# A fused graph and expert network: residual adds moved to VectorE and a new order inside a step

## Chip, cores and metric

One core of one Trainium2 chip runs the whole program. The metric is device time in microseconds (us) of one execution, lower is better; the times shown are medians over several runs.

## What is computed

64 graphs of 256 nodes with 256 features pass two layers. Each layer is a graph convolution and a mixture of experts, both on layer-normalised rows and both added to their input:

```python
x = x + relu(D^-1/2 adj D^-1/2 (LN(x) W + b))                  # layer 0, convolution
x = x + shared(LN(x)) + sum_top2 softmax(top gates) * expert   # layer 0, 4 small experts, dense
x = x + relu(D'^-1/2 (adj + I) D'^-1/2 (LN(x) W + b))          # layer 1, convolution
x = x + t + sum_top2 weight * (gelu(t w1[e] + b1[e]) w2[e] + b2[e])   # layer 1, 8 experts, t = LN(x), routed
```

All matrix products keep fp32 accuracy: each operand is split into a high and a low part, and three products are summed (`mm3`, L1249 to L1251).

## The kernel before

The program has two stages. The **graph stage** does both convolutions and the four small experts, and scatters normalised rows to the experts of layer 1. The **expert stage** gathers these rows and does the eight large experts. The change touches the graph stage only.

The graph stage works on pairs of graphs (512 rows, four tiles of 128). There are 32 pairs and 35 **steps**. A step works on four pairs at once, each at another part of its way: `a` = the newest pair (part A: T0, first convolution M0), `b` = one step older (part B: gates, shared layer S1 and S2, experts E1, EP, gated output O1), `c` = two steps older (part C: T1, second and last convolution M1), `d` = three older (part D: routing, place in the expert's list). Each step also begins the next pair (`nxt`): statistics 0, transposes of its rows xT0 and of its adjacency AT. Steps 4 to 27 are six turns of a loop over four steps; the rest is written out. Steps 3 to 30 have all parts.

Each engine has a list of its own, written by hand in a function `step`, and runs it strictly in order; semaphores order the engines against each other. Nothing else sets the order. The eight PSUM banks go round by the table `JOBS`: jobs with the same bank follow each other, and a job's first matmul waits until the job before it in that bank has been read out (`free`). Bank 7 serves, in this order, GL, S2, EP0, CBT, EP1 and O1g0; banks 0 and 1 serve xT0, AT, T0 and M0; bank 4 serves xT2k0, T1g0 and M1g0, bank 5 xT2k1, T1g1 and M1g1; G0 and O1g1 share bank 2.

What the prediction's steps touch:

- A result that goes into a product is first copied by ScalarE (its high part: `high`, L480; `high_scaled`, L487), and VectorE then writes the low part (`low`, L704 and L706; `low_scaled`, L713) and frees the bank.
- A convolution's result is scaled and rectified by ScalarE (`conv_out`, L500) into xnA or xnY. **GpSimd** adds that to x (`residual`, L1171), 128x512 twice per convolution. Then VectorE takes statistics (`stats`, L719 to L728: statistics 1 after M0, 3 after M1), GpSimd the power -1/2 (`power`, L1161, L1163), and ScalarE writes the normalised rows (`norm`, L507): xnA for statistics 0, xnB for 1, xnY for 2, and the payload for 3.
- The chain of small VectorE operations on gates and router (`choices`, L767 to L879) is a generator: between larger work, `go()` runs it to its next yield. It makes cb (L842 to L846). TensorE turns cb (job CBT, L1420), ScalarE copies it to cbT (L598), TensorE spreads it over rows (jobs G0 and G1, L1432), VectorE multiplies that by the experts' output ef (L974), ScalarE copies the high part gh (L610), VectorE writes the low part gl (L978), and O1 (L1445 and on) uses both. EP1 is the second half of the experts' second layer; ScalarE makes ef's second half from it (L493).
- TensorE's order in a full step ends with: E1e3, POS, M1g0, CBT, M1g1, EP1, G0, G1, xT0, O1 (first half), AT, O1 (second half).
- In the last step VectorE first clears b2r (L915) and makes two low parts of the large experts' weights (`weights_low`, L909). b2r takes over memory of the graph stage.

Of the kernel before, what the change touches and what calls it, by code (L numbers as in the profile page):

```python
# [8 lines left out]
fp32 = mybir.dt.float32  # L9
# [7 lines left out]
P = 128  # L17
# [76 lines left out]
def build(nc, a, out):  # L94
# [5 lines left out]
    with ctx:  # L100
# [138 lines left out]
        x1_ready, x3_ready = sem("x1_ready"), sem("x3_ready")  # L239
# [230 lines left out]
        def _(act):  # L470
# [70 lines left out]
            def step(k):  # L541
# [30 lines left out]
                if A:  # L572
                    for q in range(2):
                        conv_out(f"M0g{q}", a, xnA, q, dsc[slot(a)][:, 0, :])
# [24 lines left out]
                if C_:  # L599
                    for q in range(2):  # L600
                        conv_out(f"M1g{q}", c, xnY, q, dsc[slot(c)][:, 2, :])
                    if k[1] == 0 and k[2] == STEPS - 2:
                        weights_high(0)
                        weights_high(1)
                if B:
                    expert_out(1, b)
                    for i in range(2):

                        act.wait_ge(gated, val(b, 2, i + 1))
                        nc.scalar.activation(gh[:, i, :], ps[BANK[f"G{i}"]][:, :], ACT.Copy).then_inc(gh_ready, 1)  # L610
                if starts(k):
                    lead_rows(nxt)
                if A:
                    norm(a, "1", x[slot(a)], xnB)
# [81 lines left out]
        def _(dve):  # L696
# [12 lines left out]
            def low_scaled(job, n, dst, hi, gph, d):  # L709
# [5 lines left out]
                ins.then_inc(bank_free[BANK[job]], 1)  # L715

# [31 lines left out]
            def choices(b, d, B, D_):  # L748
# [101 lines left out]
                yield  # L850
# [60 lines left out]
            def step(k):  # L911
                a, b, c, d, nxt = k, ago(k, 1), ago(k, 2), ago(k, 3), ago(k, -1)
                A, B, C_, D_ = active(a), active(b), active(c), active(d)
                if k[1] == 0 and k[2] == STEPS - 1:
                    V.memset(b2r[:, :].bitcast(fp32), 0.0).then_inc(b2_clear, 1)  # L915
# [26 lines left out]
                for i in range(2):  # L942
                    if B:
                        low(f"E1e{i}", b, hl[:, 2 + i, :], hh[:, 2 + i, :].bitcast(fp32), ALU.max)
                    go()
# [4 lines left out]
                if B:  # L950
                    low("S2", b, s2l[:, :], s2h[:, :].bitcast(fp32), ALU.max)
                go()
# [8 lines left out]
                go()  # L961
                for _ in chain:
                    pass
                if A:
# [183 lines left out]
        def _(pool):  # L1148
# [16 lines left out]
            def residual(n, name, add, ready):  # L1165

                for q in range(2):
                    job = f"{name}g{q}"
                    pool.wait_ge(bank_free[BANK[job]], val(n, USES[BANK[job]], USE[job] + 1))
                    half = lambda b: b[:, 2 * q:2 * q + 2, :].rearrange("p a b -> p (a b)")  # L1170
                    G.tensor_tensor(half(x[slot(n)]), half(x[slot(n)]), half(add), ALU.add).then_inc(ready, 1)  # L1171

# [394 lines left out]
```

## Time and profile before

| | |
|---|---|
| median of three runs | 2080.88 us (2078.77 to 2082.82) |
| the profiled execution | 2082.34 us |
| its span, first to last instruction | 2080.1 us |
| TensorE busy | 1940.8 us, 93% of the span |
| VectorE busy | 1375.2 us, 66% |
| ScalarE busy | 1253.7 us, 60% |
| GpSimd busy | 961.6 us, 46% |
| granted TensorE clock, mean over the span | 0.976 |

The graph stage takes about three quarters of the span. A busy share is a mean over the whole span; what a term of the change is worth has to be read from one step, in the order of time. In the rows below, times are us from the span's start, a number in brackets is the idle time of that engine before the row, and the name behind the arrow is what ended it. PE is TensorE, DVE VectorE, ACT ScalarE, POOL GpSimd. A granted clock of 1.00 is 2.4 GHz, and 0.50 is 1.2 GHz.

### The profile page before, as it was taken

The numbers are of one execution on the slowest core, as the hardware profiler recorded it, in microseconds if no ns is written. First come the engines' busy times: TensorE is split into PE (matmuls) and PEld (weight loads), VectorE is DVE, ScalarE is ACT, GpSimd is POOL, SyncE is SP. The second block draws the span as 40 slices with busy tenths as digits, with TensorE's granted clock in tenths as the row PEclk, the third lists the DMA queues.
The fourth block names the chain that finished last, engine by engine and source line by source line (L and its number), as shares of the span: only waits on it lengthen the run. The fifth ranks groups of instructions, "written<-read, shape, count | busy, mean of one in ns | idle before, by whom it ended". The sixth has DMA issues, their size and how long they took to land. (4 is left out here: it accounts for less than half of the span.)

```text
span 2080.1 us, 46413 instructions
## 1 busy us (share of the span) xinstructions
PE 1940.8 (93%) x14153; PEld 1796.4 (86%) x14154; DVE 1375.2 (66%) x4575; ACT 1253.7 (60%) x2743; POOL 961.6 (46%) x926
## 2 busy tenths in 40 slices
PE   2899999999999999999999999998599999999997
PEld 2789888889899888888889988986399999999997
DVE  5567787777777787777877778756755555433332
ACT  3566666656676666666666666644256656555564
POOL 2124443443445444444434544343344444677777
PEclk9899999999999999999999999998599999999999
DMA  5101112111121111111111111003343434677775
GB/s 152 31 21 42 42 42 63 55 50 42 43 65 60 43 42 42 64 59 45 42 43 67 57 42 42 32 32 112 93 124 122 130 120 134 135 125 127 125 129 73
DMA packets 125382, 151.38 MB, mean 73 GB/s; under 512 B 17986, under 2 KB 112752, under 8 KB 125171
## 3 DMA queue, kind: packets, MB, share of 16 engines
q1 hardware_dynamic: 84902, 79.92, 13.9%
q0 software_dynamic: 38720, 67.82, 13.4%
q8 instruction: 104, 1.70, 0.3%
q10 hardware_dynamic: 1552, 1.09, 0.2%
q14 instruction: 104, 0.85, 0.1%
HBM read 76.70 MB, written 74.15 MB: 73 GB/s over the span
## 5 line engine op out<-in xcount | busy, mean ns | idle before, releaser
L1161 POOL TENSOR_TENSOR rs<-vp,minus_half 128x4 f32<-128x4 f32 (+1 forms) x128 | 174.8, 1365 | 680.2 <-DVE vp L728 575.0
L1186 POOL DMA_INDIRECT routed<-pay,idx x248 | 240.7, 970 | 87.9 <-issue 87.9
L1221 POOL DMA_INDIRECT out<-ysb,isel x136 | 211.0, 1552 | 69.2 <-issue 52.7
L1114 DVE TENSOR_TENSOR hTl<-bank,hTh 128x512 fp32r<-128x512 f32 x136 | 94.1, 692 | 199.1 <-ACT hTh L663 199.1
L1218 POOL DMA_INDIRECT out<-ysb,isel x136 | 133.9, 985 | 172.4 <-DVE ysb L1124 147.6
L663 ACT ACTIVATE hTh<-bank 128x512 fp32r<-128x512 f32 x136 | 81.3, 598 | 218.3 <-PE bank L1469 218.3
L706 DVE SCALAR_TENSOR_TENSOR hl<-bank,hh 128x512 fp32r<-128x512 f32 x192 | 128.1, 680 | 123.4 <-ACT hh L480 121.4
L719 DVE BATCH_NORM_STATS2 st<-x 128x6 f32<-128x256 f32 x512 | 177.4, 408 | 3.0 <-DMA x<-in_x 1.7
L1249 PE MATMUL bank<-w1h,gTh 128*128 x544 | 166.4, 306 | 1.2 <-DVE gTl L1108 0.7
L1108 DVE SCALAR_TENSOR_TENSOR gTl<-bank,gTh 128x512 fp32r<-128x512 f32 x136 | 94.0, 691 | 98.1 <-ACT gTh L653 97.1
L1251 PE MATMUL bank<-w1h,gTl 128*128 x544 | 154.9, 285 | 0.0
L1250 PE MATMUL bank<-w1l,gTh 128*128 x544 | 154.7, 284 | 0.0
L480 ACT ACTIVATE hh<-bank 128x512 fp32r<-128x512 f32 x192 | 111.4, 594 | 71.2 <-PE bank L1251 71.0
L1249 PE MATMUL bank<-w1h,hTh 128*128 x544 | 153.9, 283 | 0.0
L1250 PE MATMUL bank<-w1l,hTh 128*128 x544 | 153.8, 283 | 0.0
L1251 PE MATMUL bank<-w1h,hTl 128*128 x544 | 153.6, 282 | 0.0
L1249 PE MATMUL bank<-xThB,w0h 128*128 128x512 f32 x384 | 152.8, 398 | 0.0
L1250 PE MATMUL bank<-xTlB,w0h 128*128 128x512 f32 x384 | 152.5, 397 | 0.0
L1251 PE MATMUL bank<-xThB,w0l 128*128 128x512 f32 x384 | 152.2, 396 | 0.0
L1171 POOL TENSOR_TENSOR x<-x,xnA 128x512 f32<-128x512 f32 x64 | 81.5, 1300 | 65.6 <-ACT xnA L500 65.0
L1249 PEld LDWEIGHTS bank<-w1h,gTh 128*128 128x128 f32 x544 | 104.8, 193 | 3.2 <-issue 2.7
L1250 PEld LDWEIGHTS bank<-w1l,gTh 128*128 128x128 f32 x544 | 105.1, 193 | 0.0
(262 smaller groups left out, 6988.9 us busy)
## 6 DMA issues: line engine op xcount, KB each, us to landing
g<-routed SPq DMA_DIRECT2D x272, 130.5 KB, 2.3
adj<-in_adj SPq DMA_DIRECT2D x31, 512.0 KB, 4.7
x<-in_x SPq DMA_DIRECT2D x31, 512.0 KB, 4.0
out<-ysb,isel POOLq DMA_INDIRECT x272, 3.6
routed<-cst SPq DMA_DIRECT2D x32, 130.5 KB, 3.4
routed<-pay,idx POOLq DMA_INDIRECT x256, 3.9
w1l<-in_w SPq DMA_DIRECT2D x16, 256.0 KB, 6.2
adj<-in_adj ACTq DMA_DIRECT2D x1, 512.0 KB, 5.3
```

The source lines that it names most:

```text
L480: nc.scalar.activation(dst, ps[BANK[job]][:, :], func).then_inc(hi_done[BANK[job]], 1)
L706: ins = V.scalar_tensor_tensor(out=dst, in0=bank[:, :], scalar=0.0, in1=hi, op0=op, op1=ALU.subtract)
L719: ins = V.bn_stats(st[q][:, t, :], src[:, t, :])
L1108: V.scalar_tensor_tensor(out=gTl[v][:, :], in0=ps[v][:, :], scalar=LIFT, in1=gTh[v][:, :].bitcast(fp32), op0=ALU.add, op1=ALU.subtract)\
L1114: V.tensor_tensor(hTl[v][:, :], ps[4 + v][:, :], hTh[v][:, :].bitcast(fp32), ALU.subtract).then_inc(hT_lo, 1)
L1161: G.tensor_tensor(rs[q][:, 0:cols], vp[q][:, 0:cols], minus_half[:, 0:cols], ALU.pow).then_inc(pow_ready[q], 1)
L1186: G.indirect_dma_start(out=routed[i], out_offset=bass.IndirectOffsetOnAxis(ap=idx[s][:, i, t:t + 1], axis=0), in_=pay[s][:, t, :], in_offs ...
L1218: G.indirect_dma_start(out=out, out_offset=at, in_=ysb[q][:, i, :], in_offset=None, bounds_check=TOK - 1, oob_is_err=False).then_inc(retur ...
L1221: G.indirect_dma_start(out=out, out_offset=at, in_=ysb[q][:, i, :], in_offset=None, bounds_check=TOK - 1, oob_is_err=False, compute_op=ALU ...
L1249: mm(o, left[0], right[0], start=start, stop=False)
L1250: mm(o, left[0], right[1], start=False, stop=False)
L1251: return mm(o, left[1], right[0], start=False, stop=stop)
```

## The change

1. `conv_out` writes its scaled result back into the bank. VectorE adds it to x from there (new `residual`) and frees the bank; `summed` waits for its own adds ahead of the statistics. GpSimd's `residual` is gone, and `power` for statistics 1 now stands ahead of the one for statistics 0.
2. VectorE: M0's adds and statistics 1 move forward, to either side of the low of E1e0; statistics 0 move behind the low of S2. M1's adds stand around the lows of xT0, ahead of statistics 3.
3. ScalarE: the normalised rows xnB move forward, ahead of the second exponential; M1g1's `conv_out` moves behind the copies gh.
4. TensorE: M1g1 moves behind G0 and G1; O1 is done graph by graph.
5. The chain gets a named yield, "gates". In the last step VectorE waits for all of GpSimd's factors of statistics 3 before it clears b2r.

```diff
@@ scalar
-            def conv_out(job, n, dst, gph, d):
+            def conv_out(name, n, gph, d):
+                job = f"{name}g{gph}"
                 full(job, n)
                 for i in range(2):
+                    half = ps[BANK[job]][:, i * D:(i + 1) * D]
                     t = 2 * gph + i
-                    ins = nc.scalar.activation(dst[:, t, :], ps[BANK[job]][:, i * D:(i + 1) * D], ACT.Relu, scale=d[:, t:t + 1])
-                ins.then_inc(bank_free[BANK[job]], 1)
+                    ins = nc.scalar.activation(half, half, ACT.Relu, scale=d[:, t:t + 1])
+                ins.then_inc(conv_scaled[name], 1)
...
                     high("S2", b, s2h[:, :], ACT.Relu)
+                if A:
+                    norm(a, "1", x[slot(a)], xnB)
...
                 if C_:
-                    for q in range(2):
-                        conv_out(f"M1g{q}", c, xnY, q, dsc[slot(c)][:, 2, :])
...
+                    conv_out("M1", c, 0, dsc[slot(c)][:, 2, :])
                 if B:
                     expert_out(1, b)
...
+                if C_:
+                    conv_out("M1", c, 1, dsc[slot(c)][:, 2, :])
...
@@ vector
+            def residual(n, name, q):
+                job = f"{name}g{q}"
+                dve.wait_ge(conv_scaled[name], val(n, 2, q + 1))
+                half = x[slot(n)][:, 2 * q:2 * q + 2, :].rearrange("p a b -> p (a b)")
+                V.tensor_tensor(half, half, ps[BANK[job]][:, :], ALU.add).then_inc(bank_free[BANK[job]], 1)
...
-                yield
+                yield "gates"
...
                 if k[1] == 0 and k[2] == STEPS - 1:
+                    dve.wait_ge(rstd_ready["3"], PAIRS)
                     V.memset(b2r[:, :].bitcast(fp32), 0.0).then_inc(b2_clear, 1)
...
-                go()
-                for _ in chain:
-                    pass
-                if A:
-                    dve.wait_ge(x1_ready, val(a, 2, 2))
-                    stats(a, "1", x[slot(a)])
-                if starts(k):
-                    scales(nxt)
+                for mark in chain:
+                    if mark == "gates":
+                        break
...
+                if C_:
+                    residual(c, "M1", 0)
                 if starts(k):
                     lead_rows(nxt)
+                    scales(nxt)
                 if C_:
-                    dve.wait_ge(x3_ready, val(c, 2, 2))
+                    residual(c, "M1", 1)
+                for _ in chain:
+                    pass
+                if C_:
+                    summed(c, "M1")
                     stats(c, "3", x[slot(c)])
...
@@ tensor
-                if C_:
-                    conv(c, slot(c), "M1", ThY, TlY, True, (1,))
...
+                if C_:
+                    conv(c, slot(c), "M1", ThY, TlY, True, (1,))
...
+                    def gated_out(q):
+                        free(f"O1g{q}", b)
+                        for i in range(2):
...
+                            mm(o, cbT[:, cols], o_bias[:, :], start=True, stop=False)
+                            mm3(o, (s2h[:, cols], s2l[:, cols]), W("sW3", 0, D), False, False)
+                            for e in range(2):
+                                if q == 0 and i == 0:
+                                    read_out(f"G{e}", b)
...
+                    gated_out(0)
+                    if starts(k):
+                        lead_adj(nxt)
+                    gated_out(1)
```

Where rows move, as the lists of the two programs have it. First TensorE around CBT in a full step, before; bank 4 is M1g0, bank 5 M1g1, and the cst,cb rows are CBT:

```order
L1293 MATMUL bank4<-TlY,id_r 128x256
L1420 MATMUL bank7<-cst,cb 16x128 [waits bank_free7,cb_ready]
L1420 MATMUL bank7<-cst,cb 16x128 x3
L1249 MATMUL bank5<-ThY,ATh_1 128x256 [waits bank_free5]
L1250 MATMUL bank5<-TlY,ATh_1 128x256
L1251 MATMUL bank5<-ThY,ATl_1 128x256
L1249 MATMUL bank5<-ThY,ATh_1 128x256
```

and now:

```order
L1309 MATMUL bank4<-TlY,id_r 128x256
L1436 MATMUL bank7<-cst,cb 16x128 [waits bank_free7,cb_ready]
L1436 MATMUL bank7<-cst,cb 16x128 x3
L1265 MATMUL bank7<-hh,w0h 128x512 [waits bank_free7,bank_free3,bank_free2]
L1266 MATMUL bank7<-hl,w0h 128x512
L1267 MATMUL bank7<-hh,w0l 128x512
L1265 MATMUL bank7<-hh,w0h 128x512
L1266 MATMUL bank7<-hl,w0h 128x512
L1267 MATMUL bank7<-hh,w0l 128x512
L1444 MATMUL bank2<-cbT,sel_r 128x512 [waits bank_free2,bank_free7]
L1444 MATMUL bank3<-cbT,sel_r 128x512 [waits bank_free3]
```

Behind CBT now stands EP1 (the six hh, hl rows), which waits for the same bank 7 that CBT has just filled; G0 and G1 follow, and M1g1 comes only then.

Second, VectorE from the low of E1e0 (hl from bank 2) on, before; st0 are statistics 0 of the next pair:

```order
L706 SCALAR_TENSOR_TENSOR hl<-bank2,hh 128x512
L807 TENSOR_REDUCE cs_b<-ch_r1 128x8
L810 TENSOR_REDUCE cs_s<-ch_ex 128x8
L706 SCALAR_TENSOR_TENSOR hl<-bank3,hh 128x512
L813 TENSOR_TENSOR ch_oh2<-ch_r1,cs_b 128x64
L814 RECIPROCAL cs_rs<-cs_s 128x8
L719 BN_STATS st0<-x_0 128x6 x4
L724 BN_AGGR mv0<-st0 128x2 x4
L727 TENSOR_SCALAR vp0<-mv0 128x4
L728 TENSOR_SCALAR vp0<-mv0 128x4
L733 TENSOR_SCALAR dz<-deg 128x4
L735 TENSOR_TENSOR vp0<-deg,dz 128x4
```

and now, from the two adds of M0 (banks 0 and 1) on:

```order
L725 TENSOR_TENSOR x_3<-x_3,bank0 128x512
L725 TENSOR_TENSOR x_3<-x_3,bank1 128x512
L709 SCALAR_TENSOR_TENSOR hl<-bank2,hh 128x512
L823 TENSOR_REDUCE cs_b<-ch_r1 128x8
L826 TENSOR_REDUCE cs_s<-ch_ex 128x8
L735 BN_STATS st1<-x_3 128x6 x4
L740 BN_AGGR mv1<-st1 128x2 x4
L743 TENSOR_SCALAR vp1<-mv1 128x4
L744 TENSOR_SCALAR vp1<-mv1 128x4
L709 SCALAR_TENSOR_TENSOR hl<-bank3,hh 128x512
L829 TENSOR_TENSOR ch_oh2<-ch_r1,cs_b 128x64
L830 RECIPROCAL cs_rs<-cs_s 128x8
```

The adds and statistics 1 (st1) have come into this place, and statistics 0 have left it.

Third, VectorE at the gated products (L974 before, L994 now; idx_f and idx are the end of the chain), before:

```order
L877 TENSOR_REDUCE idx_f<-rt_q2 128x4
L879 CAST idx_0<-idx_f 128x8
L719 BN_STATS st1<-x_3 128x6 x4
L724 BN_AGGR mv1<-st1 128x2 x4
L727 TENSOR_SCALAR vp1<-mv1 128x4
L728 TENSOR_SCALAR vp1<-mv1 128x4
L742 TENSOR_TENSOR dsc_0<-rs0,nz 128x4
L743 COPY dsc_0<-rs0 128x4
L744 TENSOR_TENSOR dsc_0<-rs0,mask_cols 128x4
L974 TENSOR_TENSOR bank2<-bank2,ef 128x512
L974 TENSOR_TENSOR bank3<-bank3,ef 128x512
L978 TENSOR_TENSOR hl<-bank2,hh 128x512
```

and now:

```order
L893 TENSOR_REDUCE idx_f<-rt_q2 128x4
L895 CAST idx_0<-idx_f 128x8
L994 TENSOR_TENSOR bank2<-bank2,ef 128x512
L994 TENSOR_TENSOR bank3<-bank3,ef 128x512
L998 TENSOR_TENSOR hl<-bank2,hh 128x512
L998 TENSOR_TENSOR hl<-bank3,hh 128x512
L725 TENSOR_TENSOR x_1<-x_1,bank4 128x512
L707 TENSOR_TENSOR xTlA<-bank0,xThA 128x512
L707 TENSOR_TENSOR xTlA<-bank1,xThA 128x512
L758 TENSOR_TENSOR dsc_0<-rs0,nz 128x4
L759 COPY dsc_0<-rs0 128x4
L760 TENSOR_TENSOR dsc_0<-rs0,mask_cols 128x4
```

The end of the chain still stands ahead of the gated products; statistics 1 have gone from between them, and an add of M1 (bank 4) has come in behind the lows gl.

## Rows read from the trace of the kernel before

**Rows 1.** window of the full steps: width, busy us by engine, clock, DMA, GB/s.

```profile
139.00:1345.00 1206.00, 1172.39 (x8330) 1072.25 (x8329) 921.65 (x3424) 786.69 (x1794) 522.75 (x553) 1.00 0.15 49
```

**Rows 2.** waits of TensorE, whole span: us in total, times, longest.

```profile
PE bank L1445 <- DVE hl L978: 22.1, 32, 0.9
...
PE bank L1274 <- issue: 7.8, 5, 1.8
...
PE bank L1249 <- DVE s2l L706: 5.4, 5, 1.6
PE bank L1420 <- DVE cb L846: 3.6, 10, 1.6
```

**Rows 3.** timeline of TensorE, one full step: start, us, ..., [idle before <-releaser].

```profile
685.73 0.60 PE L1420 MATMUL bank<-cst,cb 128*16 128x128 f32 x4
686.09 0.36 PE L1249 MATMUL bank<-ThY,ATh 128*128 128x256 f32 x1
...
690.71 0.37 PE L1445 MATMUL bank<-o_bias,cbT 128*128 128x256 f32 x1
...
692.14 0.39 PE L1445 MATMUL bank<-o_bias,cbT 128*128 128x256 f32 x1 [0.70 <-DVE hl L978]
...
694.93 0.37 PE L1445 MATMUL bank<-o_bias,cbT 128*128 128x256 f32 x1
...
695.48 0.28 PE L1445 MATMUL bank<-o_bias,cbT 128*128 128x256 f32 x1
```

**Rows 4.** timeline of ScalarE, the same step.

```profile
686.37 0.59 ACT L598 ACTIVATE cbT<-bank 16x512 fp32r<-16x512 f32 x1
```

**Rows 5.** timeline of TensorE in step 1, which has no last convolution.

```profile
87.39 0.61 PE L1420 MATMUL bank<-cst,cb 128*16 128x128 f32 x4 [1.57 <-DVE cb L846]
89.03 0.52 PE L1249 MATMUL bank<-hh,w0h 128*128 128x512 f32 x1 [1.03 <-ACT cbT L598]
```

**Rows 6.** timeline of VectorE, the same full step as Rows 3.

```profile
673.05 0.23 DVE L802 TENSOR_TENSOR ch_r<-ch_r,cs_m 128x64 f32<-128x64 f32 x1
...
674.86 0.69 DVE L706 SCALAR_TENSOR_TENSOR hl<-bank,hh 128x512 fp32r<-128x512 f32 x1 [0.47 <-ACT hh L480]
675.47 1.19 DVE L813 TENSOR_TENSOR ch_oh<-ch_r,cs_b 128x64 f32<-128x64 f32 x1
...
681.55 0.88 DVE L713 SCALAR_TENSOR_TENSOR TlY<-bank,dsc,ThY 128x256 fp32r<-128x256 f32 x2 [1.03 <-ACT ThY L487]
...
685.39 0.17 DVE L846 TENSOR_TENSOR cb<-ch_c,cb 128x16 fp32r<-128x16 f32 x1
...
687.56 1.41 DVE L719 BATCH_NORM_STATS2 st<-x 128x6 f32<-128x256 f32 x4
...
689.61 0.16 DVE L728 TENSOR_SCALAR vp<-mv 128x4 f32<-128x4 f32 x1
...
697.22 1.29 DVE L991 TENSOR_TENSOR x<-x,bank 128x512 f32<-128x512 f32 x2
```

**Rows 7.** timeline of GpSimd, the same step.

```profile
674.01 2.55 POOL L1171 TENSOR_TENSOR x<-x,xnA 128x512 f32<-128x512 f32 x2
```

**Rows 8.** groups of ScalarE by line and form: busy us, mean ns, idle before.

```profile
L671 ACT ACTIVATE bank<-bank,g 128x256 f32<-128x256 f32 x136 | 67.3, 536 | 0.0
...
L500 ACT ACTIVATE xnY<-bank,dsc 128x256 f32<-128x256 f32 x128 | 52.8, 461 | 20.8 <-PE bank L1293 20.8
```

**Rows 9.** group of GpSimd by line and form (columns as in Rows 8).

```profile
L1161 POOL TENSOR_TENSOR rs<-vp,minus_half 128x4 f32<-128x4 f32 x96 | 101.2, 1054 | 575.0 <-DVE vp L728 575.0
```

**Rows 10.** timeline of the last step, three engines.

```profile
1454.53 5.10 POOL L1161 TENSOR_TENSOR rs<-vp,minus_half 128x4 f32<-128x4 f32 x1 [2.74 <-DVE vp L728]
...
1461.08 2.07 ACT L507 ACTIVATE pay<-x,rs 128x256 f32<-128x256 f32 x4 [7.08 <-POOL rs L1163]
...
1470.43 0.19 DVE L777 COPY ch_lg<-bank 128x32 f32<-128x32 f32 x1 [9.50 <-PE bank L1383]
```

**Rows 11.** window of a stretch at the lower clock (columns as in Rows 1).

```profile
89.32:92.73 3.41, 3.41 (x10) 2.60 (x9) 0.93 (x6) 0.69 (x1) 1.21 (x2) 0.50 0.02 5
```

More of the change, by code:

```diff
@@ L238, in build @@
         scale_ready = sem("scale_ready")
-        x1_ready, x3_ready = sem("x1_ready"), sem("x3_ready")
+        conv_scaled = {n: sem("conv_scaled" + n) for n in ("M0", "M1")}
         shift_ready, exp_ready, diff_ready, exp2_ready, cb_ready = (sem(s) for s in ("shift_ready", "exp_ready", "diff_ready", "exp2_ready", "cb_ready"))
@@ L610, in step @@
                         nc.scalar.activation(gh[:, i, :], ps[BANK[f"G{i}"]][:, :], ACT.Copy).then_inc(gh_ready, 1)
+                if C_:
+                    conv_out("M1", c, 1, dsc[slot(c)][:, 2, :])
+                if k[1] == 0 and k[2] == STEPS - 2:
+                    weights_high(0)
+                    weights_high(1)
                 if starts(k):
                     lead_rows(nxt)
-                if A:
-                    norm(a, "1", x[slot(a)], xnB)
                 if starts(k):
@@ L715, in low_scaled, with summed @@
                 ins.then_inc(bank_free[BANK[job]], 1)
+            def residual(n, name, q):
[3 more added lines that the diff above has]
+                V.tensor_tensor(half, half, ps[BANK[job]][:, :], ALU.add).then_inc(bank_free[BANK[job]], 1)
+            def summed(n, name):
+                for q in range(2):
+                    job = f"{name}g{q}"
+                    dve.wait_ge(bank_free[BANK[job]], val(n, USES[BANK[job]], USE[job] + 1))
             def stats(n, q, src):
@@ L941, in step @@
                     go()
-                for i in range(2):
-                    if B:
-                        low(f"E1e{i}", b, hl[:, 2 + i, :], hh[:, 2 + i, :].bitcast(fp32), ALU.max)
-                    go()
+                if A:
+                    for q in range(2):
+                        residual(a, "M0", q)
+                if B:
+                    low("E1e0", b, hl[:, 2, :], hh[:, 2, :].bitcast(fp32), ALU.max)
+                go()
+                if A:
+                    summed(a, "M0")
+                    stats(a, "1", x[slot(a)])
+                if B:
+                    low("E1e1", b, hl[:, 3, :], hh[:, 3, :].bitcast(fp32), ALU.max)
+                go()
+                if B:
+                    low("S2", b, s2l[:, :], s2h[:, :].bitcast(fp32), ALU.max)
+                go()
                 if starts(k):
@@ L1163, in power @@
                 G.tensor_tensor(rs[q][:, 12:16], vp[q][:, 12:16], rs[q][:, 0:T], ALU.mult).then_inc(rstd_ready[q], 1)
[L1165 to L1171, printed above, removed]
             def send(n):
@@ L1198, in step @@
                 if A:
[L1199 removed]
+                    power(a, "1", T)
                 if starts(k):
                     power(nxt, "0", 12)
[L1202 to L1203 removed]
                 if C_:
[L1205 removed]
                     power(c, "3", T)
@@ L1421, in step @@
                     filled(job, ins)
-                if C_:
-                    conv(c, slot(c), "M1", ThY, TlY, True, (1,))
-                if k[1] == 0 and k[2] == STEPS - 2:
-                    expert_sums(0, 1)
                 if B:
@@ L1432, in step @@
                         filled(job, mm(ps[BANK[job]][:, :], sel_r[:, i * P:(i + 1) * P], cbT[:, :], start=True, stop=True))
+                if C_:
+                    conv(c, slot(c), "M1", ThY, TlY, True, (1,))
+                if k[1] == 0 and k[2] == STEPS - 2:
+                    expert_sums(0, 1)
                 if starts(k):
@@ L1437, in step @@
                 if B:
-                    for i in range(2):
-                        if i == 1 and starts(k):
-                            lead_adj(nxt)
-                        parts = [(q, ps[BANK[f"O1g{q}"]][:, i * D:(i + 1) * D], slice((2 * q + i) * P, (2 * q + i + 1) * P)) for q in range(2)]
-                        for q, o, cols in parts:
-                            if i == 0:
-                                free(f"O1g{q}", b)
+                    def gated_out(q):
+                        free(f"O1g{q}", b)
+                        for i in range(2):
+                            o, cols = ps[BANK[f"O1g{q}"]][:, i * D:(i + 1) * D], slice((2 * q + i) * P, (2 * q + i + 1) * P)
                             mm(o, cbT[:, cols], o_bias[:, :], start=True, stop=False)
                             mm3(o, (s2h[:, cols], s2l[:, cols]), W("sW3", 0, D), False, False)
-                        for e in range(2):
-                            if i == 0:
-                                read_out(f"G{e}", b)
-                            for q, o, cols in parts:
+                            for e in range(2):
+                                if q == 0 and i == 0:
+                                    read_out(f"G{e}", b)
                                 ins = mm3(o, (gh[:, e, cols], gl[:, e, cols]), W("eW3", e * D, D), False, e == 1)
-                                if e == 1 and i == 1:
-                                    filled(f"O1g{q}", ins)
+                        filled(f"O1g{q}", ins)
+                    gated_out(0)
+                    if starts(k):
+                        lead_adj(nxt)
+                    gated_out(1)
             pe.wait_ge(misc, 16)
```

14 lines of the change are left out of this document (1 added, 13 removed).

## The prediction

> **What bounds the kernel now.** Read the window of the full steps first [rows 1]. Of its 1206 us TensorE is busy 1172, at the full granted clock, VectorE 922, ScalarE 787, GpSimd 523. So a step of the graph stage lasts as long as TensorE's own instruction list plus the few waits in it, and the table of TensorE's waits is read next [rows 2]. It shows how little can be won there: 22.1 us before the first matmul of the gated output (L1445), once in each of the 32 steps that have it, 5.4 us on the low half of S2, 3.6 us on the gate table cb, and 7.8 us of loop turns that no engine is named for. Then one full step is read in order of time [rows 3 to 7]; each term below comes from there.
>
> **The change, part by part, for one full step.**
>
> *The wait before O1 goes: -0.88 us.* The same four matmuls stand twice in O1. Undisturbed they take 0.55 us (694.93 to 695.48); with the wait for gl between them it is 1.43 (690.71 to 692.14) [rows 3]. After the change the second half of the last convolution, the sixteen matmuls that now begin at 686.09, lies between the gated products and O1, nearly 2 us in which VectorE and ScalarE finish gh and gl. I cost that wait at nothing afterwards; its cover is that convolution half, and if the cover were gone the 0.88 would stay.
>
> *EP1 now waits for a copy: +0.92 us.* CBT and EP1 share bank 7, so EP1 must wait until ScalarE has copied cbT out of it. Before, the convolution half covered this: it starts 0.36 us after CBT does [rows 3]. Now EP1 stands in its place. The copy starts 0.64 us after CBT's start and takes 0.59 [rows 4], and with 0.05 for the semaphore EP1 starts 1.28 us after CBT's start, not 0.36. Step 1 of the kernel before has just this order, since it has no last convolution yet, and there EP1 waits 1.03 us and starts 1.64 us after CBT [rows 5]. So the bounds are 0.92 and 1.28; I take 0.92, as in step 1 ScalarE was still busy with another row.
>
> *CBT itself comes later: +0.95 us.* CBT waits for cb, which VectorE makes at the end of its chain of small operations; ten of 32 steps already wait for it [rows 2], so there is no slack. The change puts two adds and statistics 1 in front of cb. An add from a bank in this form takes 0.65 (1.29 for two), the statistics 2.1 (687.56 to 689.61 and its end) [rows 6]: 3.4 us in all. Three things are given back. L813 took 1.19 us, where the same shape took 0.23 at 673.05, and it ended at 676.66, just as GpSimd's pair of adds did (674.01 and 2.55) [rows 6, 7]; without those adds I take the 0.96 as gone. Two waits of VectorE, 0.47 for hh and 1.03 for ThY, are filled with work [rows 6]. That leaves 3.4 - 2.46 = 0.95 late. The bounds are 0, if an earlier wait of VectorE also gives way, and 3.4, if nothing does.
>
> *Statistics 3 come later: +0.5 us.* Their two adds, 1.3 us, now stand in VectorE's own list, one on either side of the lows of xT0, and the second waits for a convolution half that runs after the gated products. GpSimd's factors, the rows for the payload and with them the first transposes of the next step follow. Between nothing and 1.3 us I take 0.5: the convolution half has also moved about 2 us of TensorE's work, less the 0.88, into the time between EP1 and the next step.
>
> *Work that is moved and hidden.* Statistics 0 of the next pair now come behind S2's low. GpSimd's factors and the normalised rows then end about when CBT does, and cbT's copy stands behind those rows on ScalarE; later statistics would show there at once. The normalisation for xnB, 2 us on ScalarE, moves into an idle stretch before the second exponential; ThY is late by it, but VectorE is then at statistics 0. GpSimd loses 5 us a step and none of it was on the path. SP issues the same loads against the same semaphores.
>
> *The scaled convolution is written back in place.* The nearest row for a bank-to-bank form is L671, 536 ns, against 461 for today's form into SBUF [rows 8]. L671 also takes a bias, so I take 461 and keep 75 ns for the range; two pairs of these lie on the path, 0.3 us a step, some 9 us in all. By the Trainium skill, ScalarE: Activation LUTs, section Step-by-step: what each stage is for, a bank is the faster destination for ScalarE; by that the sum would be up to 9 us smaller instead, and the row speaks against it.
>
> *The sum of the step.* -0.88 + 0.92 + 0.95 + 0.5 = +1.49 us. Steps 2 to 30 are 29: +43 us.
>
> **The ends.** In seven of these steps a loop turn holds TensorE for about 1.6 us (7.8 in five) [rows 2]; VectorE catches up by about half of it, -5. In step 0 the statistics for the next pair now come behind two adds and statistics 1, with 1.3 + 2.1 + 2.5 us where GpSimd's adds took 2.55: +3.4. In the last step the change makes VectorE wait, before it clears b2r and subtracts the weights, for GpSimd's last factors. Before, these ran together: that power took 5.10 us, against a mean of 1.05 [rows 9, 10], while VectorE worked until 1460.93, 9.50 before its next row. Alone it should take 1.05, and ScalarE's row at 1461.08, for which the whole chain to the expert stage waits, comes 4.1 earlier; what VectorE puts off fits into those 9.50. One add instead of GpSimd's is worth another 0.6 there. The clock: after the waits of 1.57 and 1.03 in step 1 it stood at 1.2 GHz for 3.41 us [rows 5, 11], which costs half of that, 1.7. Two waits of this kind now come in every step, though shorter; I allow three such stretches, +5.
>
> Total: 43 - 5 + 3.4 - 4.1 - 0.6 + 5 = +42. The profiled execution took 2082.34 us, with 2.2 around its span of 2080.1; that makes 2124. It lies 1.5 above the median of the runs, so I forecast **2123 us**, 2.0% slower.
>
> **The rivals.**
>
> *The clock gives way in every step.* For: the only place in the kernel before with CBT's wait and EP1's wait in a row has the lower clock right after it [rows 5, 11]. Against: there the two sum to 2.6 us, here to about 1.9, and the waits of 0.7 in each step have never cost it [rows 1, 3]. Price: 28 steps at 1.7 are +48 where I have +5: 2166 us.
>
> *cb comes in time: the other side.* If VectorE's waits absorb all of the 3.4 us, the step pays 0.92 - 0.88, +1.2 in all, and statistics 3 are on time. Then the edges decide: -4.1 - 0.6 + 3.4, and the waits for S2's low and cb, 5.4 and 3.6, go too: -9, 2072 us. For: VectorE is busy 922 of 1206 us. Against: CBT waits for it already. It decides at about 0.3 us a step: with less lateness than that the kernel is faster.
>
> *Half of it.* With cb 0.4 late and statistics 3 on time a step costs 0.45: 13 us over the 29 steps, and 2088 us with the ends.
>
> *The change does not do all it says.* The mark "gates" is meant to let the gated products go ahead of the rest of the chain. The twelfth call of go() already takes that mark, and the listing of VectorE's order shows the rest of the chain in front of them as before. It costs nothing: the rest, 685.39 to 687.56 [rows 6], ends before G can be full.
>
> **How the numbers follow.** Around the forecast, 2100 to 2145, with either value of the in-place write: 0.60. The clock, 2145 to 2175: 0.20. Half of it and less, to 2085: 0.08. Within 0.2% of 2080.88, which is about what a measurement can tell from no change: 0.05. cb in time: 0.07. The range from 2088 to 2168 leaves out the other side, no change, and the far end of the clock's case. Faster 0.07, same 0.05, slower 0.88.
>
> **What would show it.** O1's first matmuls without a wait on gl. EP1 waiting for cbT in every full step, by 0.6 to 1.0, and CBT for cb by about 0.8 in place of 22.1 us for gl. A step of about 43.8 us from one adj transpose to the next. L813's successor at 0.2 us. The last power at about 1 us. I am wrong if CBT's waits stay near 3.6 us in total, if the clock leaves 1.00 in the full steps, or if a wait appears that is not named here.

## The result, and the profile after

The changed kernel takes 2121.64 us (median of four runs, 2120.19 to 2124.76) against 2081.85 for the kernel before in the same runs: 1.0194 times as long, with a 95% interval of 1.0176 to 1.0212. Its profiled execution took 2121.35 us, with a span of 2119.5.

TensorE's waits over the whole span, as in [rows 2]:

```profile
PE bank L1265 <- ACT cbT L602: 25.9, 32, 1.8
PE bank L1436 <- DVE cb L862: 15.2, 31, 2.2
...
PE bank L1290 <- issue: 7.2, 4, 1.9
...
PE bank L1290 <- DVE ATl L707: 2.7, 3, 1.4
```

O1's 22.1 us behind gl are gone, and so are the 5.4 behind S2's low. EP1 now waits 25.9 us for cbT, CBT 15.2 for cb instead of 3.6. In these rows that is some 10 us more (AT's low had 2.0 before); the kernel is 40 us slower. The table leaves out short gaps, so a step is read by the starts of its rows. TensorE, one full step:

```profile
579.15 0.60 PE L1436 MATMUL bank<-cst,cb 128*16 128x128 f32 x4 [0.40 <-DVE cb L862]
580.52 0.47 PE L1265 MATMUL bank<-hh,w0h 128*128 128x512 f32 x1 [0.77 <-ACT cbT L602]
...
584.34 1.03 PE L1277 MATMUL bank<-cst,xnA 128*128 128x128 f32 x8
585.13 0.36 PE L1458 MATMUL bank<-o_bias,cbT 128*128 128x256 f32 x1
586.40 0.28 PE L1458 MATMUL bank<-o_bias,cbT 128*128 128x256 f32 x1
...
587.58 1.04 PE L1346 MATMUL bank<-cst,adj 128*128 128x128 f32 x8
...
590.96 0.39 PE L1290 MATMUL bank<-brow,ones_r 128*128 128x256 f32 x1
...
592.75 1.09 PE L1277 MATMUL bank<-cst,xnB 128*128 128x128 f32 x8
593.98 0.65 PE L1277 MATMUL bank<-cst,pay 128*128 128x128 f32 x4
```

EP1 starts 1.37 us behind CBT (it was the convolution half, 0.36 behind, in [rows 3]). O1 now does a tile's ten matmuls in a row, and its second tile starts 1.27 behind the first without a wait. Then comes something that no wait of the table shows: from the adj transposes to T0's first row it is 3.38 us, from there to the xnB rows 1.79, and from these to the payload's 1.23. The kernel before, an ordinary step, has 3.23, 1.64 and 0.87:

```profile
651.82 1.03 PE L1330 MATMUL bank<-cst,adj 128*128 128x128 f32 x8
...
655.05 0.28 PE L1274 MATMUL bank<-brow,ones_r 128*128 128x256 f32 x1
...
656.69 1.03 PE L1261 MATMUL bank<-cst,xnB 128*128 128x128 f32 x8
657.56 0.60 PE L1261 MATMUL bank<-cst,pay 128*128 128x128 f32 x4
```

VectorE, in the step of the change that was just shown, says why T0 is late:

```profile
582.51 1.30 DVE L994 TENSOR_TENSOR bank<-bank,ef 128x512 f32<-128x512 f32 x2 [1.33 <-PE bank L1444]
583.87 1.29 DVE L998 TENSOR_TENSOR hl<-bank,hh 128x512 fp32r<-128x512 f32 x2
585.08 0.68 DVE L725 TENSOR_TENSOR x<-x,bank 128x512 f32<-128x512 f32 x1
585.90 1.29 DVE L707 TENSOR_TENSOR xTlA<-bank,xThA 128x512 fp32r<-128x512 f32 x2
...
587.32 0.68 DVE L725 TENSOR_TENSOR x<-x,bank 128x512 f32<-128x512 f32 x1
588.10 1.41 DVE L735 BATCH_NORM_STATS2 st<-x 128x6 f32<-128x256 f32 x4
...
590.15 0.16 DVE L744 TENSOR_SCALAR vp<-mv 128x4 f32<-128x4 f32 x1
590.23 1.28 DVE L707 TENSOR_TENSOR ATl<-bank,ATh 128x512 fp32r<-128x512 f32 x2
```

T0 needs bank 0, and the first of the two lows of AT frees it at about 590.87 (half of 1.28 behind 590.23); T0 starts at 590.96. From the gated products to these lows VectorE takes 7.72 us without a pause worth naming. In the kernel before:

```profile
392.15 1.30 DVE L974 TENSOR_TENSOR bank<-bank,ef 128x512 f32<-128x512 f32 x2
...
398.03 1.28 DVE L704 TENSOR_TENSOR ATl<-bank,ATh 128x512 fp32r<-128x512 f32 x2
```

There it was 5.88. The change put two adds (1.36) and the three small rows of `scales` (0.2) into this stretch; with short pauses it is 1.84 us longer. The payload's transposes are late by the same adds on another way, since the factors of statistics 3 start behind the row at 590.15:

```profile
590.39 1.01 POOL L1188 TENSOR_TENSOR rs<-vp,minus_half 128x4 f32<-128x4 f32 x1 [12.62 <-DVE vp L744]
591.77 2.08 ACT L509 ACTIVATE pay<-x,rs 128x256 f32<-128x256 f32 x4 [2.47 <-POOL rs L1190]
```

ScalarE's last payload row ends at 593.85, and the transposes start at 593.98.

To compare kernels, each of the steps was cut at four starts in TensorE's list. The table has the medians over the 29 steps from 2 to 30, in us; "adj to GL" is called the head of a step below:

| | adj to GL | GL to M1g0 | M1g0 to CBT | CBT to xT0 | xT0 to adj | step |
|---|---|---|---|---|---|---|
| before | 8.30 | 23.66 | 1.98 | 4.19 | 4.17 | 42.31 |
| the change | 9.15 | 23.60 | 2.56 | 5.22 | 3.24 | 43.79 |
| the last step's wait alone | 8.30 | 23.67 | 1.98 | 4.19 | 4.17 | 42.31 |
| half back | 9.64 | 23.63 | 2.56 | 4.19 | 4.40 | 44.43 |
| statistics 1 back | 9.35 | 23.63 | 1.98 | 5.21 | 3.24 | 43.40 |
| adds alone | 9.68 | 23.64 | 1.98 | 4.19 | 5.18 | 44.73 |
| half split | 9.66 | 23.61 | 2.55 | 4.27 | 3.45 | 43.56 |
| add in the wait | 9.21 | 23.64 | 2.54 | 5.23 | 3.24 | 43.87 |
| mark works | 11.95 | 23.64 | 2.52 | 5.23 | 3.24 | 46.58 |
| four edits in before | 10.96 | 24.11 | 2.33 | 4.26 | 3.24 | 44.43 |
| M1 by GpSimd | 8.38 | 23.65 | 2.54 | 5.23 | 3.24 | 43.01 |
| M1 by GpSimd, split | 8.88 | 23.61 | 2.56 | 4.27 | 3.45 | 42.78 |
| M0 and tail | 8.29 | 23.66 | 1.98 | 4.19 | 4.16 | 42.27 |
| the same, padded | 8.30 | 23.72 | 1.99 | 4.20 | 4.16 | 42.38 |

### The profile page after: what moved, and what is told of

Same layout as the page of the kernel before. It is cut to its first block and busy times, and to the rows that moved or that the text cites. A ratio compares the mean times of both kernels' runs of the same rounds, so it can differ in the third digit from the quotient of the medians.

```text
span 2119.5 us, 46459 instructions
## 1 busy us (share of the span) xinstructions
PE 1965.2 (93%) x14153; PEld 1803.3 (85%) x14154; DVE 1401.6 (66%) x4703; ACT 1252.4 (59%) x2743; POOL 799.6 (38%) x798
## 5 line engine op out<-in xcount | busy, mean ns | idle before, releaser
L1188 POOL TENSOR_TENSOR rs<-vp,minus_half 128x4 f32<-128x4 f32 (+1 forms) x128 | 170.3, 1330 | 968.4 <-DVE vp L744 862.4
L1205 POOL DMA_INDIRECT routed<-pay,idx x248 | 245.5, 990 | 88.4 <-issue 88.4
L509 ACT ACTIVATE xnB<-x,rs 128x256 f32<-128x256 f32 x128 | 66.6, 591 | 87.8 <-POOL rs L1190 87.8
L509 ACT ACTIVATE pay<-x,rs 128x256 f32<-128x256 f32 x128 | 66.5, 591 | 82.1 <-POOL rs L1190 82.1
L502 ACT ACTIVATE bank<-bank,dsc 128x256 f32<-128x256 f32 x256 | 101.8, 434 | 15.4 <-PE bank L1267 7.2
```

The lines of the kernel that those rows point to most:

```text
L509: ins = nc.scalar.activation(dst[:, t, 0:D], src[:, t, :], ACT.Identity, scale=rs[q][:, t:t + 1], bias=rs[q][:, 12 + t:13 + t])
L1188: G.tensor_tensor(rs[q][:, 0:cols], vp[q][:, 0:cols], minus_half[:, 0:cols], ALU.pow).then_inc(pow_ready[q], 1)
L1205: G.indirect_dma_start(out=routed[i], out_offset=bass.IndirectOffsetOnAxis(ap=idx[s][:, i, t:t + 1], axis=0), in_=pay[s][:, t, :], in_offs ...
```

## The experiments

Ratios are to the kernel before, run beside each; tables of waits are of the stretch 400:1350.

### Half back

```diff
@@ tensor: conv M1g1 again between CBT and EP1
+                if C_:
+                    conv(c, slot(c), "M1", ThY, TlY, True, (1,))
                 if B:
                     experts_mid(b, 1)
@@ scalar: both conv_out of M1 together again
```

> The change, with M1g1 put back between CBT and EP1 on TensorE and next to M1g0's scaling on ScalarE; O1 stays graph by graph. In the profile of the change a step is 1.47 us longer than before, by starts in TensorE's list: CBT later 0.58, EP1 behind CBT 1.03, the products at the head of the step (behind statistics 3) 0.86, O1 shorter 0.94. If these are separate terms, as forecast: EP1's wait for cbT falls from 0.78 us to 0 (-1.03), the statistics 3 are on time again (-0.86), and O1's wait for gl comes back, now on the low of G1 in its fifth matmul, about 1.4; together -0.5 a step, 2107 us. Rival, the adds on VectorE are what costs, not the order on TensorE: EP1's wait only moves to the next matmul that uses cbT, O1's wait comes on top, and the time is 2121 to 2148 us.

Measured: 2136.74 us, 1.0278 (1.0261 to 1.0295), slower than the change. EP1's wait is gone, O1's is back (+1.16), and the head of the step, forecast to be on time again, is 0.49 later than in the change:

```profile
PE bank L1289 <- DVE ATl L706: 15.0, 21, 1.8
PE bank L1264 <- DVE hl L997: 13.7, 21, 0.7
PE bank L1435 <- DVE cb L861: 9.1, 22, 0.5
```

So EP1's wait is not a price of its own that undoing the order returns: with G some 0.9 us later, VectorE's list behind G ends later as well, and T0 waits for AT's low (15.0 us in 21 steps).

### Statistics 1 back

```diff
@@ vector
-                    summed(a, "M0")
-                    stats(a, "1", x[slot(a)])
...
                     if mark == "gates":
                         break
+                if A:
+                    summed(a, "M0")
+                    stats(a, "1", x[slot(a)])
@@ scalar: the rows xnB again behind lead_rows; gpsimd: power "0" again ahead of power "1"
```

> The change, with M0's adds where it puts them, but statistics 1 behind cb again, the rows xnB behind the lows of xT0 and GpSimd's powers in the old order. As forecast, the work ahead of cb is what makes CBT late: with 2.1 us less of it CBT waits no more (0.43 us to 0), so -0.58 a step, and statistics 0 come earlier as well, so that EP1 starts 1.28 us behind CBT and not 1.39: together about -20, 2101 us. Rival: VectorE's old waits (0.47 and 1.03) come back and take the 2.1 again, CBT stays late, 2121 us. A third: statistics 1 now stand between cb and the gated products, gl comes later than M1g1 covers, and a wait of O1 for gl of up to 0.7 us takes the gain back, 2115 to 2125 us.

Measured: 2104.78 us, 1.0124 (1.0104 to 1.0144). CBT's 0.58 is gone to the hundredth, with M0's two adds still ahead of cb: the adds cost CBT nothing, the statistics all of it. EP1 starts 1.37 behind CBT as in the change, though statistics 0 now end 1.4 us earlier against CBT: EP1 is held by the order of CBT, copy, EP1 and not by the rows xnA. O1 does not wait (3.24), against the third guess, but 0.20 of the gain is lost at the head.

### The last step's wait alone, in the kernel before

```diff
+                    dve.wait_ge(rstd_ready["3"], PAIRS)
                     V.memset(b2r[:, :].bitcast(fp32), 0.0).then_inc(b2_clear, 1)
```

> The kernel before with one edit, the wait of VectorE for GpSimd's last factors ahead of clearing b2r. As forecast, the power 5.10 us falls to about 1.05 and the expert stage begins 4.1 us earlier: 2077 us. Rival: GpSimd is held by VectorE's clearing and subtracting all the same, now in the scatters that follow (in the profile of the change the first scatter of the last step took 4.74 us), and the end of the stage waits for those: 2081 us.

Measured: 2075.33 us, 0.9972 (0.9958 to 0.9985). GpSimd in the last step, where [rows 10] have 5.10 for the power:

```profile
1453.27 1.04 POOL L1162 TENSOR_TENSOR rs<-vp,minus_half 128x4 f32<-128x4 f32 x1 [2.74 <-DVE vp L728]
1454.39 0.20 POOL L1164 TENSOR_TENSOR rs<-vp,rs 128x4 f32<-128x4 f32 x1
1455.15 4.74 POOL L1187 DMA_INDIRECT routed<-pay,idx  x1 [0.56 <-issue]
1460.19 1.83 POOL L1187 DMA_INDIRECT routed<-pay,idx  x1 [0.30 <-issue]
1462.33 0.96 POOL L1187 DMA_INDIRECT routed<-pay,idx  x1 [0.30 <-issue]
```

Both theories saw something: GpSimd is still held while VectorE clears and subtracts, but in two scatters (4.74 and 1.83 against 0.96) that nothing waits for in time, and the 4.1 us are won: from the last adj to TensorE's first row of the expert stage it is 148.7 us, before 155.1.

### The adds alone, in the kernel before

```diff
@@ vector, ahead of statistics 1 and, likewise, of statistics 3
-                    dve.wait_ge(x1_ready, val(a, 2, 2))
+                    for q in range(2):
+                        residual(a, "M0", q)
+                    summed(a, "M0")
@@ scalar: conv_out in place, as in the change; gpsimd: its residual is gone
```

> The kernel before with VectorE's adds from the bank and the scaling in place alone; each pair of adds stands right ahead of its statistics, and every other order is that of before. As forecast, adds cost where they stand ahead of something that is waited for: M0's pair, 1.3 us, stands ahead of the gated products, less the 0.96 that VectorE's small operation gets back when GpSimd adds no more; so O1's wait for gl grows by about 0.34 us a step, +10, 2091 us. CBT does not wait more than before (3.6 us in total or less), and statistics 3 come some 0.6 us earlier. Rival one, VectorE has the time: no change, 2079 to 2083 us. Rival two, VectorE's extra 2.6 us a step are on the path: +38 to +75, 2119 to 2156 us.

Measured: 2146.30 us, 1.0324 (1.0307 to 1.0342), the dearest of the single parts.

```profile
PE bank L1453 <- DVE hl L995: 36.8, 21, 2.0
PE bank L1282 <- DVE ATl L706: 14.3, 17, 2.0
```

O1's wait for gl grows from 0.70 to 1.75 us a step, and T0 waits for AT's low. Of the 2.6 us that four adds take, 2.42 show in the step (44.73 against 42.31). That is the second rival. VectorE is idle for a quarter of the full steps, 922 of 1206 us busy [rows 1], but from cb to AT's low it has no pause above 0.15 us in the kernel before.

### Half split

```diff
+                if C_:
+                    conv(c, slot(c), "M1", ThY, TlY, True, (1,), (0,))
                 if B:
                     experts_mid(b, 1)
...
                 if C_:
-                    conv(c, slot(c), "M1", ThY, TlY, True, (1,))
+                    conv(c, slot(c), "M1", ThY, TlY, True, (1,), (1,))
```

> The change, with M1g1 on TensorE in two halves: its first tile between CBT and EP1, its second where the change has it, behind G1. With M1g1 put back whole, EP1's wait went but O1's came back (1.16 us) and the statistics 3 stayed late. If EP1's 1.03 us is the order of TensorE alone: half a convolution, 0.95 us, covers all but 0.1 of it, and the other 0.95 with xT0's 0.8 still covers gl, so that O1 does not wait: about -1 a step, 2092 us. Rival: VectorE's list from the gated products on sets the end of the step; then what TensorE wins before G is lost again at the head of the next step, where T0 waits for the low part of AT and xT3 for the payload: 2115 to 2122 us.

Measured: 2112.84 us, 1.0153 (1.0129 to 1.0176). EP1 no longer waits for cbT, and TensorE waits for AT's low instead, 16.4 us in 22 steps. The rival holds, though the time is 2 us below its range: 0.95 won behind CBT, 0.21 and 0.51 lost behind xT0 and at the head.

### An add in VectorE's wait

```diff
                     if mark == "gates":
                         break
+                if C_:
+                    residual(c, "M1", 0)
...
-                if C_:
-                    residual(c, "M1", 0)
                 if starts(k):
                     lead_rows(nxt)
```

> The change, with VectorE's add of M1g0 put ahead of the gated products, where VectorE waits 1.34 us for G (29.5 us in 22 steps). If the late head of the next step (0.86 us, T0 behind AT's low and xT3 behind the payload) is VectorE's list behind G, this takes one add, 0.65 us, out of it: -0.5 to -0.65 a step, 2102 to 2107 us, and EP1's wait and CBT's stay. Rival, the head is late because M1g1 comes later on TensorE, and the add of M1g0 is not in that chain: no change, 2121 us.

Measured: 2115.67 us, 1.0164 (1.0138 to 1.0189), which can't be told from the change; the profiled span is the same, 2119.5, and the ordinary step 43.87. VectorE's waits in 400:1350:

```profile
DVE bank L996 <- PE bank L1444: 16.8, 21, 1.1
DVE xTlA L707 <- ACT xThA L480: 15.6, 22, 0.9
```

The wait for G fell from 1.34 to 0.80, and 0.71 came up at the lows of xT0, which now wait for ScalarE's xThA. The theory missed that second bound: the stretch that counts begins at xThA (on ScalarE behind gh and M1g1's scaling), and only what stands behind it lengthens the step.

### A mark that works

```diff
-                    go()
+                    if i == 0:
+                        go()
                 for mark in chain:
                     if mark == "gates":
                         break
```

> The change, with one call of the chain fewer ahead of the loop that looks for the mark, so that the gated products do go ahead of the rest of the chain. The forecast holds that the mark's having no effect costs nothing. VectorE waits 1.34 us for G in the change; without the 2.1 us of the rest ahead of it, it waits 3.4 and does the rest later, ahead of statistics 3: if the head of the next step hangs on statistics 3, +2.1 a step, 2180 us. Rival: gl comes earlier and is waited for, the time falls below 2121 us. Third: neither is on the path, 2121 us.

Measured: 2188.17 us, 1.0514 (1.0488 to 1.0539). VectorE's wait for G rises to 3.4 us (72.0 in 21 steps), TensorE's for AT's low to 1.93 (38.6 in 20), and the head is 2.80 later. The first guess holds, and TensorE's clock adds to it: in the nine steps without a loop turn and without a stretch at 0.50 a step is 45.75 us, 1.96 more than in the change, and in the 15 with such a stretch 46.60. The mark that has no effect does not merely cost nothing: it saves some 66 us.

### Four edits of order in the kernel before

```diff
@@ tensor, scalar: M1g1 split as above, its conv_out behind gh; the last step's wait
@@ vector
-                go()
-                for _ in chain:
-                    pass
...
                     lead_rows(nxt)
+                for _ in chain:
+                    pass
```

> The kernel before, GpSimd's adds and VectorE's statistics 1 in their old places, with four edits of order: the last step's wait of VectorE (alone 0.28% faster), M1g1's second tile behind G1 on TensorE, its scaling behind the copies gh on ScalarE, and the rest of the chain behind the lows of xT0 on VectorE. EP1 stays covered by the first tile, the gated products no longer stand behind the rest of the chain, and the second tile lies before O1: O1's wait for gl, 0.88 a step, goes: -25 beside the -5 of the last step, 2050 us. Rival: the payload's end and statistics 3, now 1.1 us later on VectorE, hold T0 and xT3 of the next step: -5 to +5, 2075 to 2085 us.

Measured: 2151.61 us, 1.0330 (1.0300 to 1.0360), far above both guesses. O1's wait is gone, as in the change, and the rest of the chain, moved into the same stretch of VectorE's list, is paid for at T0:

```profile
PE bank L1275 <- DVE ATl L705: 37.1, 21, 1.9
PE bank L1250 <- DVE s2l L707: 6.7, 11, 1.3
```

### M1's adds back on GpSimd, and with the half split

```diff
-                    conv_out("M1", c, 0, dsc[slot(c)][:, 2, :])
+                    conv_to("M1g0", c, xnY, 0, dsc[slot(c)][:, 2, :])
@@ vector: both residual(c, "M1", ...) are gone
@@ gpsimd
+                    residual(c, "M1", xnY, x3_ready)
                     power(c, "3", T)
```

> The change, with M1's adds back on GpSimd from xnY; M0's adds stay with VectorE and every place in the orders stays. If VectorE's list from the gated products to AT's low sets the head of the next step, two adds (1.3 us) less in it bring back the head's 0.86 us a step and leave CBT's 0.58 and EP1's 1.03: 2121 - 25 = 2096 us. Rival: the second half of M1g1 comes so late that GpSimd's add (1.27 us against 0.65) keeps statistics 3 just as late: 2121 us or some more.

> The kernel just described, with M1g1 in two halves on TensorE besides, its first tile between CBT and EP1. In the change alone this split moved EP1's wait to T0, behind AT's low, and gave 0.23 us a step. With 1.3 us less in VectorE's list some of the 1.03 should now be kept: 2066 to 2085 us. Rival: VectorE's list, whose gated products start 1 us earlier only if G is what they wait for, stays the longest, and the split moves the wait again: 2096 us.

Measured: 2122.04 us, 1.0190 (1.0170 to 1.0209), and 2125.65, 1.0208 (1.0188 to 1.0227). Without the two adds, of which one stood behind xThA, 0.77 of the head's 0.85 comes back (step 43.01), as the first guess has it; that the time is the rival's is chance. The split gives 0.23 more (42.78) and no more than in the change: of the 0.96 that it wins behind CBT 0.71 goes at the head and behind xT0, so its rival holds. But at five loop turns something new stands, in the first of the two:

```profile
PE bank L1279 <- ACT cbT L611: 17.2, 22, 0.8
PE bank L1402 <- DVE xTlB L716: 13.9, 4, 3.5
```

The steps with a loop turn last 51.1 to 51.6 us, in the change 45.0 to 46.6; each holds 6.83 us at the lower clock from this wait on, in the change 3.41 or none.

### M0's adds and the last step's wait, in the kernel before

```diff
@@ vector: M0's adds where the change has them, statistics 1 in the old place
+                if A:
+                    for q in range(2):
+                        residual(a, "M0", q)
                 for i in range(2):
                     if B:
                         low(f"E1e{i}", b, hl[:, 2 + i, :], hh[:, 2 + i, :].bitcast(fp32), ALU.max)
```

> The kernel before with two edits: the last step's wait of VectorE, and M0's adds made by VectorE where the change puts them, ahead of the low of E1e0 (M1's adds stay with GpSimd, statistics 1 and every other order stay). With statistics 1 moved back, M0's adds ahead of cb cost CBT nothing (1.98 us from M1g0 to CBT, as before). So here they should cost nothing and give back the 0.96 us for which VectorE's small operation waited on GpSimd, and the waits for cb (3.6 us): 2067 to 2075 us. Rival: 1.3 us more work for VectorE makes cb later or gl later: 2080 to 2110 us.

Measured: 2090.40 us, 1.0039 (1.0023 to 1.0055). The ordinary step is 42.27 us, 0.04 below the kernel before, and CBT waits no more; the loop turns take it back. VectorE at one of them:

```profile
357.44 0.88 DVE L724 SCALAR_TENSOR_TENSOR TlA<-bank,dsc,ThA 128x256 fp32r<-128x256 f32 x2 [3.34 <-ACT ThA L488]
361.75 1.29 DVE L715 TENSOR_TENSOR xTlB<-bank,xThB 128x512 fp32r<-128x512 f32 x2 [3.43 <-issue]
```

One row runs, and then VectorE stands for 3.43 us while nothing that the profile shows is awaited. At the other four turns it is 3.61, 2.39, 3.36 and 1.98. TensorE waits for the row behind it (3.2 us here), and its granted clock is 0.50 from 361.97 to 372.21.

### The same, with padding

```diff
+        pad = keep("pad", [P, 4])
...
+                if C_:
+                    for i in range(4 if k[1] != 0 and k[2] % RING == 1 else 3):
+                        V.memset(pad[:, i:i + 1], 0.0)
                 chain = choices(b, d, B, D_) if B or D_ else iter(())
```

> The kernel before with the last step's wait and M0's adds by VectorE, as in the run before (2090 us, although its ordinary step is 42.27 us against 42.32), and one edit more: three or four clears of a scratch column at the head of each step on VectorE, 13 in a turn of the loop, where VectorE waits anyway. They compute nothing. In that run VectorE stood still for 3.4 to 3.6 us behind the first row of five loop turns, with nothing named that it waited for, and so did the two kernels whose list for VectorE has the same 706 instructions in a turn; kernels with 691 and 720 do not show it. The padding makes it 720. If the stall hangs on where the list lies: it goes, and the time is 2064 to 2076 us, below both kernels. Rival: the stall comes from GpSimd and VectorE each doing the adds of one convolution, or from the loads at that moment, and stays: 2088 to 2096 us.

Measured: 2068.92 us, 0.9918 (0.9893 to 0.9943), faster than both kernels, and than the last step's wait alone (0.9972).

```profile
357.31 0.12 DVE L946 MEMSET pad<- 128x1 f32 x3 [3.28 <-issue]
359.09 0.88 DVE L725 SCALAR_TENSOR_TENSOR TlA<-bank,dsc,ThA 128x256 fp32r<-128x256 f32 x2 [1.66 <-ACT ThA L489]
359.88 1.28 DVE L716 TENSOR_TENSOR xTlB<-bank,xThB 128x512 fp32r<-128x512 f32 x2
```

The time is as expected and its reason only in part: the stall did not go, it is 3.28 us and now stands ahead of the first row of the turn, where VectorE has to wait for ThA in any case (another 1.66). The five steps with a loop turn are now 12.3 us longer than ordinary ones in all, without the padding 37.0 and in the kernel before 13.6. The ordinary step gains nothing (42.38 against 42.31): apart from the ends, what M0's adds on VectorE win over the kernel before lies in four steps that waited for S2's low, together 6.2 us longer than the rest there and ordinary here.

## Why the forecast was right, and where it was not

The time was forecast at 2123 us and came at 2121.6; a step at +1.49 us and came at +1.48. That the kernel gets slower, and by which four terms, was read rightly; that the sum is so close is luck, since errors of +0.35 and -0.37 cancel inside a step and others outside it. Two of the prediction's own signs of being wrong came: a wait that it does not name, T0's for AT's low, and a clock below 1.00, 0.99 in the full steps.

- **O1's wait**, -0.88: -0.93 (4.17 to 3.24). Right, and so is its cover: with the convolution half put back the wait is back.
- **EP1 behind the copy**, +0.92: +1.03, within its bounds. But it was added up as if it were separate. Half back and half split show that it is not: TensorE's order up to G is one chain, VectorE's list up to AT's low another, and shortening the first alone wins 0.23 us.
- **CBT later**, +0.95: +0.58, mis-sized. VectorE's list from the lows of xT2 to cb grew by 0.62 us (14.15 to 14.77), not by 3.4 - 2.46. Statistics 1 back splits that sum: the adds are free there and the statistics cost the 0.58. L813's part was as read: its successor takes 215 ns against a mean of 1061.
- **Statistics 3 later**, +0.5: +0.85, mis-sized, and this was the term that mattered. In the step shown some 0.4 of it comes at the payload, by the path that the prediction gives, 0.3 at T0 behind AT's low, which it does not name, and 0.17 right ahead of GL; VectorE's list has both behind the same adds. T0's became the long one in the variants where VectorE's list ended later still or TensorE's got shorter. The trace of before held the answer: VectorE runs from 392.15 to AT's low at 398.03 almost without a pause, so what is put in there shows. Of the two adds one stands behind xThA, 0.68 us, and without both of them 0.77 comes back.
- **The scaling in place**, 461 taken and 536 feared: it takes 434 ns.

```profile
L502 ACT ACTIVATE bank<-bank,dsc 128x256 f32<-128x256 f32 x256 | 101.8, 434 | 15.4 <-PE bank L1267 7.2 <-PE bank L1309 3.9
...
L829 DVE TENSOR_TENSOR ch_oh<-ch_r,cs_b 128x64 f32<-128x64 f32 x34 | 7.3, 215 | 0.1
```

  The Trainium skill, ScalarE: Activation LUTs, section Step-by-step: what each stage is for, holds a bank for the faster destination. The trace agrees, by 27 to 33 ns, and the row that spoke against it (L671, with a bias) [rows 8] was the wrong neighbour.
- **The ends.** Step 0, +3.4: the step from the first to the second adj grew from 21.8 to 25.6. Loop turns, -5: the five steps with one were 13.6 us longer than ordinary ones in all and are 12.3; one held a stretch at the lower clock before and four do now, so that with 1.7 taken off for each, an estimate, 11.9 became 5.5. The last step, -4.7: from the last adj to TensorE's first row of the expert stage it is 152.3 us, not 155.1, as the steps in between grew too. The wait alone is worth 0.28%, by the mechanism named. And the sum leaves out S2's low, which only a rival has: the four full steps that waited for it, 6.2 us longer than ordinary ones in all, are ordinary now.
- **The clock**, +5 for three stretches: the full steps have five stretches of 3.41 us at 0.50 (as 155.5 to 158.91) where before had one, four more, about 7 by the forecast's price; this and S2's low all but cancel. The rival with a lower clock in every step did not come: the full steps stand at 0.99. What it feared was seen in the kernel whose mark works: TensorE waits 1.9 us for AT's low in each step, and 15 of 24 ordinary steps hold 3.41 us at 0.50, as 521.30 to 524.71 behind a wait that ends at 520.47.

```profile
144.00:1386.00 1242.00, 1196.28 (x8335) 1080.06 (x8334) 947.24 (x3533) 786.97 (x1794) 381.12 (x440) 0.99 0.15 48
155.50:158.91 3.41, 3.41 (x10) 2.63 (x9) 0.66 (x2) 2.26 (x7) 1.17 (x2) 0.50 0.01 3
```

- **The rivals with cb in time or half late** needed statistics 3 on time as well, which the adds ruled out. That the mark does nothing was read rightly from the order, and that it is better so was not seen.

What stays open: what M1g1's place on TensorE costs without the adds on VectorE, since no run moves it alone in the kernel before; and what VectorE waits for at the loop turn. The three kernels that show the stall behind their first row have 706 VectorE instructions in a turn; those with 691 and 720 don't show it there. But only one padding was tried, and the loads of the next pair run at that moment too.

## What to carry to other kernels

Work is free on an engine with idle time only if it stands where the idle time is: M0's adds ahead of cb cost the ordinary step nothing, while four adds behind it cost 2.42 of their 2.6 us. Before adding up waits, follow each engine's list from the last thing that it waits for to the first thing that waits for it; where two such lists end within a microsecond of each other, shortening one shows little. And read loop turns apart from ordinary steps, since an edit can win in 24 steps and lose it in five.

## What the runs showed of the hardware

- At the loop turn VectorE can stand still for 2.0 to 4.0 us with no releaser (four kernels, five turns each), and 13 clears more in a turn moved the place where it stands. By the Trainium skill, Runtime: NRT & Kernel Launch, section Instruction fetch mechanics, a taken branch to code outside the loaded two pages has to fetch its target's page before it can go on. That the stall lies at the turn agrees with that; no run here shows the fetch itself.
- GpSimd and VectorE hold each other up in both directions: VectorE's L813 took 1061 ns in the mean beside GpSimd's adds and 215 without them; GpSimd's power took 5.10 and its scatter 4.74 us beside VectorE's clearing and subtracting, 1.04 and 0.96 otherwise. The Trainium skill, SBUF — State Buffer, section Who interferes with whom, has VectorE rows with two SBUF inputs contend with GpSimd rows that read SBUF; L813 is such a row, and the trace agrees.
